# Reordering the second of nine steps in part two of a fused four-block kernel: square layers around the output projection, chunk by chunk, and the norms of x3 placed differently

## What was changed

TensorE, ScalarE and VectorE get an order of their own for the second step. On TensorE all of layer m comes ahead of project_o. Layer n is computed by output chunks (column_n: the four contributions to one PSUM bank in a row, one release for each), two of them between project_o and turn_h, one ahead of mlp_out and one behind it. ScalarE takes m0 to m3 ahead of the squares of h, n0 ahead of hT, n1 behind it, and copies the scan's second quarter there. VectorE finishes the scan of tile 2 and computes x3's norms ahead of the sums of the scan's first half. A second Ring has the new order with the same banks. One constant changes in the step before: AT_X, the number of scan operations of tile 1 ahead of tile 0's x3 norms, goes from 58 to 54. The work itself is the same.

```diff
+        ring2_second = Ring(None, [(A2, f"{n}{c}") for c in range(HC) for n in "ab"] + [(A2, f"m{c}") for c in range(HC)]
+                            + [(A1, "wo"), (A2, "n0"), (A2, "n1"), (A1, "hT")] + [(A1, f"{n}{c}") for c in range(HC) for n in "gu"]
+                            + [(A2, "n2"), (A1, "fo"), (A2, "n3"), (A2, "y"), (A1, "x3T")], place2)
...
# TensorE
+            def column_n(t, turn, c):
+                wait_free(f"n{c}", turn)
+                for k in range(HC):
+                    pe.wait_ge(a2_act, CREDIT + A2.emptied(f"m{k}", t))
+                    last = pe.matmul(ps[:, ring2.bank(f"n{c}"), :], f_h2[:, k, c * P:(c + 1) * P], hid_b[:, k, :],
+                                     start=(k == 0), stop=(k == HC - 1))
+                last.then_inc(a2_ready, 1)
...
+            def second_step(before):
+                now = {A1: 1, A2: 0}
+                turn = (now, before, ring2_second)
+                gates_ab(0, turn)
+                for k in range(HC):
+                    layer_m(0, turn, k)
+                project_o(1, turn)
+                column_n(0, turn, 0)
+                column_n(0, turn, 1)
+                turn_h(1, turn)
+                gates_gu(1, turn)
+                column_n(0, turn, 2)
+                mlp_out(1, turn)
+                column_n(0, turn, 3)
+                last_out(0, turn, lambda: turn_x3(1, turn, 1))
+                return now
...
-            now = step(1, 0, 0, now, 1, 3)
+            now = second_step(now)
...
# ScalarE
+            def second_step():
+                take_ab(0, 0)
+                take_ab(0, 1)
+                keep_history(1, 1, 3)
+                place_behind(1, 1, 3)
+                take_ab(0, 2)
+                take_ab(0, 3)
+                keep_history(2, 0, 0)
+                place_behind(2, 0, 0)
+                for c in range(HC):
+                    take_m(0, c)
+                square_h(1)
+                take_n(0, 0)
+                take2(A1, "hT", 1, hn_T).then_inc(a1_act, 1)
+                keep_history(2, 0, 1)
+                place_behind(2, 0, 1)
+                take_n(0, 1)
+                for c in range(HC):
+                    take_gu(1, 0, c)
+                keep_history(2, 0, 2)
+                place_behind(2, 0, 2)
+                take_n(0, 2)
+                keep_history(2, 0, 3)
+                take_n(0, 3)
+                apply_x3(1, 1)
+                take2(A1, "x3T", 1, x3_T).then_inc(a1_act, 1)
+                place_behind(2, 0, 3)
...
-            step(2, 1, 0, None, 0, True, 1)
+            second_step()
...
# VectorE
+                if x3_ahead:
+                    further(DVE_SCAN)
+                    norm_x3(mlp, 1 - h, Order(v, ln3_done, DVE_LN, mlp, CREDIT))
                 if scanned is not None:
                     upto(AT_S if mlp is not None else AT_FIRST)
                     for r in range(CH):
                         sum_out(scanned, 0, r)
                         further(2)
                 further(DVE_SCAN)
-                if mlp is not None and not early_x3:
+                if mlp is not None and not early_x3 and not x3_ahead:
                     norm_x3(mlp, 1 - h, Order(v, ln3_done, DVE_LN, mlp, CREDIT))
...
-            step(2, 1, None, 0)
+            step(2, 1, None, 0, False, True)
...
-AT_Y, AT_H_FIRST, AT_H, AT_X, AT_S, AT_FIRST = 4, 21, 26, 58, 60, 44
+AT_Y, AT_H_FIRST, AT_H, AT_X, AT_S, AT_FIRST = 4, 21, 26, 54, 60, 44
```

More of the change, by code:

```diff
@@ L457, in build @@
                      (A2, "y", 5), (A1, "x3T", 4)])
-        ring2 = Ring(None, [(hand, use) for hand, use, _ in turns2], {use: bank for _, use, bank in turns2})
+        place2 = {use: bank for _, use, bank in turns2}
+        ring2 = Ring(None, [(hand, use) for hand, use, _ in turns2], place2)
+        ring2_second = Ring(None, [(A2, f"{n}{c}") for c in range(HC) for n in "ab"] + [(A2, f"m{c}") for c in range(HC)]
+                            + [(A1, "wo"), (A2, "n0"), (A2, "n1"), (A1, "hT")] + [(A1, f"{n}{c}") for c in range(HC) for n in "gu"]
+                            + [(A2, "n2"), (A1, "fo"), (A2, "n3"), (A2, "y"), (A1, "x3T")], place2)
         y_banks = [ring2.bank("y"), ring2.bank("n0")]
@@ L1540, in _, with wait_free @@
             pe.wait_ge(g_act, CREDIT + B * len(G.order))
+            def wait_free(use, turn):
+                now, before, ring = turn
+                ring.wait_free(pe, use, now, before)
             def transposes2(use, turn, srcs):
-                ring2.wait_free(pe, use, *turn)
+                wait_free(use, turn)
                 bank = ps[:, ring2.bank(use), :]
@@ L1550, in project_o @@
                 pe.wait_ge(o_loaded, CREDIT + (t + 1) * 16)
-                ring2.wait_free(pe, "wo", *turn)
+                wait_free("wo", turn)
                 bank = ps[:, ring2.bank("wo"), :]
@@ L1580, in square_layer @@
                     if k == 0:
-                        ring2.wait_free(pe, f"{n}{c}", *turn)
+                        wait_free(f"{n}{c}", turn)
                     last = pe.matmul(ps[:, ring2.bank(f"{n}{c}"), :], w[:, k, c * P:(c + 1) * P], src[:, k, :],
@@ L1617, in last_out_halves @@
             def last_out_halves(t, turn):
-                ring2.wait_free(pe, "y", *turn)
+                wait_free("y", turn)
                 for half in range(2):
@@ L1627, in last_out_halves, with step @@
                     last.then_inc(a2_ready, 1)
-            def step(mlp, last, h, before, o_at=0, h_at=2):
+            def step(mlp, last, h, before):
                 now = {hand: t for hand, t in ((A1, mlp), (A2, last)) if t is not None}
-                turn = (now, before)
+                turn = (now, before, ring2)
                 if last is not None:
@@ L1639, in step @@
                         layer_m(last, turn, k)
-                    if mlp is not None and k == o_at:
+                    if mlp is not None and k == 0:
                         project_o(mlp, turn)
@@ L1643, in step @@
                             idle_matmuls(24, 5)
-                    if mlp is not None and k == h_at:
+                    if mlp is not None and k == 2:
                         turn_h(mlp, turn)
@@ L1979, in place_behind, with step @@
                     place_wv(t + 1, 1 - h, q - 2)
-            def step(scanned, mlp, last, done, h, more=True, behind=None):
+            def second_step():
[25 more added lines that the diff above has]
+                place_behind(2, 0, 3)
+            def step(scanned, mlp, last, done, h, more=True):
                 if last is not None:
@@ L1984, in step @@
                         take_ab(last, c)
-                        if c == 1 and behind is not None:
-                            keep_history(behind, 1 - h, 3)
-                            place_behind(behind, 1 - h, 3)
                 if scanned is not None:
@@ L2694, in norm_last, with step @@
                 o.end('DVE_LN4')
-            def step(scanned, mlp, done, h, early_x3=False):
+            def step(scanned, mlp, done, h, early_x3=False, x3_ahead=False):
                 further = upto = lambda n: None
```

## What the kernel has to compute

```python
# block 3: delta-rule attention with a gated MLP
o = delta_rule(q, k, v, beta).reshape(B, S, D)     # a scan over the tokens
h = hidden_states + o @ Wo
y = rmsnorm(h, ln2)
h = h + jax.nn.silu(y @ Wg) * (y @ Wu) @ Wd        # D = 128, hidden 512
x3 = _layernorm(x2 + h)
# block 4
h = jax.nn.silu(_tlin(x, w1_w, w1_s)) * _tlin(x, w2_w, w2_s)    # 128 -> 512
h = jax.nn.gelu(_tlin(h, h1_w, h1_s))              # 512 -> 512, layer "m"
h = jax.nn.gelu(_tlin(h, h2_w, h2_s))              # 512 -> 512, layer "n"
x4 = _layernorm(x3 + _tlin(h, w3_w, w3_s))
```

## The kernel as it stood

| | |
|---|---|
| time, median of 3 runs | 1262.46 us (1262.18 to 1263.49) |
| profiled execution | 1262.32 us, its span 1260.6 us |
| PE busy | 1123.2 us (89%) |
| DVE busy | 938.1 us (74%) |
| ACT busy | 624.2 us (50%) |
| POOL busy | 443.2 us (35%) |
| chain that ended last | PE 68%, DVE 18%, ACT 7%, issue 5% |
| granted TensorE clock, mean | 0.949 |

### One profiled run, no edit

One profiled execution on the slowest core, in us unless ns is written; L12 is line 12 of the kernel. 1 busy time (PEld: TensorE's weight loads), 2 busy tenths in 40 slices (PEclk: granted clock), 3 DMA queues, 4 the chain that ended last, 5 costly groups with the idle time before them and its releaser, 6 DMA issues.

```text
span 1260.6 us, 19062 instructions
## 1 busy us (share of the span) xinstructions
PE 1123.2 (89%) x6017; PEld 593.1 (47%) x6017; DVE 938.1 (74%) x2152; ACT 624.2 (50%) x1233; POOL 443.2 (35%) x576
## 2 busy tenths in 40 slices
PE   5989999999999999999999920588999999999997
PEld 2434455554554445635546510343545545555453
DVE  5647637666687887878987999998889898897131
ACT  1160744736637456375384512334665575565542
POOL 3040321302345154262530002443745637546310
PEclk8989999999999998999999965699999999999999
DMA  4221020221322313313212654302022021110000
GB/s 119 77 85 43 28 91 10 87 69 34 118 63 90 104 35 117 79 61 118 62 38 64 169 143 128 80 10 53 18 53 61 18 61 48 22 33 9 17 9 9
DMA packets 85107, 79.83 MB, mean 63 GB/s; under 512 B 42128, under 2 KB 62736, under 8 KB 83024
## 3 DMA queue, kind: packets, MB, share of 16 engines
q1 hardware_dynamic: 84768, 78.88, 22.5%
q10 hardware_dynamic: 272, 0.13, 0.0%
HBM read 43.17 MB, written 35.00 MB: 62 GB/s over the span
## 4 chain that ended last, share of the span: by engine, by line
PE 68%; DVE 18%; ACT 7%; issue 5%; POOL 1%; DMA 1%; SPq 1%; ACTq 0%; DVEq 0%; POOLq 0%
PE ps L1582 15%; PE ps L1563 8%; PE ps L1059 6%; PE ps L1133 5%; PE ps L1094 5%; PE ps L1104 4%; PE ps L1097 3%; PE ps L1120 3%; PE ps L1573 3%; ACT arena L1719 2%; DVE arena L2190 2%; PE ps L1210 2%; PE ps L1200 2%; ACT arena L1692 2%; PE ps L1162 2%
## 5 line engine op out<-in xcount | busy, mean ns | idle before, releaser
L2190 DVE TENSOR_REDUCE arena<-ps 128x4 f32<-128x512 f32 (+2 forms) x192 | 198.0, 1042 | 49.0 <-PE ps L1097 47.5
L1582 PE MATMUL ps<-arena,late 128*128 128x512 f32 x512 | 226.8, 595 | 0.3 <-ACT arena L1913 0.3
L1692 ACT ACTIVATE arena<-ps 128x512 f32<-128x512 f32 (+2 forms) x196 | 106.8, 568 | 225.1 <-PE ps L1059 113.2
L1719 ACT ACTIVATE arena<-ps 128x1024 f32<-128x1024 f32 (+3 forms) x256 | 169.0, 711 | 33.9 <-PE ps L1120 32.7
L869 POOL TENSOR_SCALAR_AFFINE_SELECT arena<-arena 128x512 f32<-128x512 f32 x128 | 89.5, 702 | 234.8 <-ACT arena L1719 234.8
L1582 PEld LDWEIGHTS ps<-arena,late 128*128 128x128 f32 x512 | 96.2, 191 | 114.3 <-issue 111.9
L975 POOL TENSOR_TENSOR arena<-arena 128x256 f32<-128x256 f32 x128 | 93.4, 730 | 131.5 <-issue 88.7
L1913 ACT ACTIVATE arena<-ps,f_s 128x512 f32<-128x512 f32 x128 | 83.2, 688 | 108.7 <-PE ps L1582 98.6
L1563 PE MATMUL ps<-arena,late 128*128 128x512 f32 x256 | 114.9, 601 | 2.1 <-ACT arena L1913 2.1
L1104 PE MATMUL ps<-mask_qk,ident_b 128*128 128x512 bf16 x349 | 94.6, 397 | 14.4 <-DVE arena L2632 14.4
L1059 PE MATMUL ps<-ident,arena 128*128 128x128 f32 (+1 forms) x576 | 92.5, 295 | 11.5 <-ACT arena L1692 7.0
(11 more groups left out here) (235 smaller groups left out, 1871.8 us busy)
## 6 DMA issues: line engine op xcount, KB each, us to landing
qr<-q_rep SPq DMA_DIRECT2D x16, 512.0 KB, 4.0
kr<-k_rep SPq DMA_DIRECT2D x16, 512.0 KB, 4.8
scan_d<-late SPq DMA_DIRECT2D x6, 1104.0 KB
arena<-scan_d SPq DMA_DIRECT2D x12, 552.0 KB, 6.7
q_rep<-hilo SPq DMA_DIRECT2D x24, 256.0 KB, 3.0
k_rep<-hilo SPq DMA_DIRECT2D x24, 256.0 KB, 3.2
proj_d<-arena SPq DMA_DIRECT2D x8, 768.0 KB, 5.1
late<-proj_d SPq DMA_DIRECT2D x6, 768.0 KB, 4.4
```

Of the source, the lines that this page charges most:

```text
L1582: last = pe.matmul(ps[:, ring2.bank(f"{n}{c}"), :], w[:, k, c * P:(c + 1) * P], src[:, k, :], start=(k == 0), stop=(k == HC - 1))
L1692: return act.activation(dst, src(ps[:, bank, :]), func, **kw)
L1719: act.activation(prob[:, gg % 2, 2 * pr:2 * pr + 2, p_off[jt]:p_off[jt] + w], ps[:, bank:bank + 2, 0:w], ACT.Exp).then_inc(p_taken, 1)
L2190: v.tensor_reduce(heads[:, 2 * pr:2 * pr + 2, gs[0]:gs[-1] + 1], ps[:, at:at + 2, 0:len(gs) * w].rearrange("p q (n w) -> p q n w", w=w), X ...
```

## Forecast, written ahead of the run

Time was set by when TensorE reaches its gapless steps and whether VectorE keeps ahead; VectorE's smaller gain counts: 2.1 + 1.6 + 3.3 - 1.2 = 5.8 us, giving 1256.7 us, range 1253.8 to 1260.2.

## On the chip

The kernel needs nearly the same time, 0.2% less.

The changed kernel took 1260.80 us (median of 20 runs, 1257.20 to 1262.58), the kernel before 1262.96 us (20 runs, 1261.57 to 1265.95). The ratio is 0.998, 95% interval 0.9973 to 0.9987: shorter by 2.2 us, some 0.2%, a small difference but clear of the noise, where 5.8 us had been forecast.

What follows compares the result with a forecast made beforehand.

Steps and rivals of the forecast that it cites:

- the norms moved ahead of the sums: Second step, VectorE: x3's norms of tile 1 ahead of the first-half sums cover a wait of 3.32 us.
- an earlier copy: Second step: copying the scan's second quarter earlier removes 1.59 us of VectorE's waits.
- new waits: Second step, VectorE: about 0.6 us for wo and 0.6 us for fo come back as a loss.
- The norms of tile 0 four scan operations sooner: Step before the second: AT_X moves tile 0's norms up, so the gates start 2.1 us sooner.
- the lower of the two cases: VectorE's 3.62 us wait for tile 1's products shrinks by 2.1 us, not nearly all as with gates at full clock.
- All of layer m over the outputs' trip through DRAM, and two chunks of layer n over h's norm: Second step, TensorE: layer m covers the 4.15 us wait for the scan's outputs; n0 and n1 cover h's norm.
- VectorE's smaller gain: Third step: VectorE gains only 5.8 us against TensorE's some 9 us, so TensorE gives about 3 us back by waiting.
- The steady steps: Six TensorE steps of 51.0 us from 906 us, without a gap, carry the remaining 5.8 us to the end.

## Review

### Why the prediction got the direction right and the size wrong

**The main cause.** The forecast was 5.8 us faster; it came to 2.2 us (ratio 0.998, interval 0.9973 to 0.9987). What was won came from the constant that starts tile 0's norms four scan operations sooner: alone in the kernel before it gave a ratio of 0.9975. What is missing is contention between VectorE and GpSimd in the norms of tile 1 that the change had moved. With GpSimd's products of the scan's third quarter held back until these norms were done, and nothing else altered, two additions of four elements fell from 1.93 and 3.31 us to 1.14 and 0.15 us, and the kernel took 1256.74 us, a ratio of 0.9944 to the kernel before it in the same series (1264.38 us); by the ratios that is 4.5 us less than the changed kernel, by the traces 4.4.

**The step that failed: the norms moved ahead of the sums were to cover a wait of 3.32 us and to take no longer than before.** VectorE's gain was added up as 2.1 us for the constant, 1.6 us for an earlier copy, 3.3 us for the norms in their new place, less 1.2 us for new waits. That takes the norms to be as long in the new place as in the old one, and has no term for what they meet there. In the new place GpSimd was at its products, which it had not been for most of the norms before: the program lets it wait for the norms ahead of the fourth quarter. From the residual addition to the last operation the norms took 9.3 us (890.95 to 900.26) instead of 4.7 (899.24 to 903.93), so the missing term is 4.6 us. The sign of it stood in the trace of the kernel before. Its timeline of VectorE:

```profile
900.86 0.49 DVE L2096 TENSOR_TENSOR slot_T<-arena 128x4 f32<-128x4 f32 x1
901.27 0.15 DVE L2097 TENSOR_TENSOR slot_T<-arena 128x4 f32<-128x4 f32 x1
```

and of GpSimd:

```profile
900.88 0.44 POOL L977 TENSOR_TENSOR arena<-e_w,arena 128x128 f32<-128x128 f32 x1
```

One addition took three times as long as the next, and ended when GpSimd's last product did (901.35 and 901.32 us). It was the same hold-up on a small scale, and it stood again in the five steps after it (0.47 to 0.49 us each, at 951.30 us for one). Near the end of the same trace three more operations on four elements with two SBUF inputs took 1.19, 1.20 and 1.18 us (at 1217.99, 1219.21 and 1220.64 us) beside four GpSimd products of 5.29 us together. The Trainium skill, page "SBUF — State Buffer", section "Who interferes with whom", says that a VectorE instruction with two inputs in SBUF contends with GpSimd instructions that read SBUF, and that one with at most one SBUF input outside the 2-port modes does not; this case's trace agrees, since the scan's products with one input in PSUM (0.61 to 0.63 us) and the batch-norm statistics (0.87 us for four) kept their lengths beside GpSimd's work while the two additions did not. The same page of the Trainium skill, section "SBUF: two separate sides", has the port pair taken for a whole instruction by whoever starts first; here the wait was longer than one instruction, 3.31 us across GpSimd products of 0.29 to 0.73 us each. No run shows the ports themselves; what the runs show is that the additions were long only beside GpSimd's products.

**The norms ahead of the sums as a gain: wrong.** The forecast was that the norms would fill VectorE's wait of 3.32 us for GpSimd's products. The wait went, but into the additions. With the norms put back behind the sums, x3 was turned at the same time (83.7 us after tile 0's projection, against 83.6), the projection of the third step waited no longer for the outputs (1.54 us in the changed kernel), and the kernel took 1258.41 us, a ratio of 0.9953. VectorE is better off waiting for products with the sums done than held in an addition with the sums to come.

**The norms of tile 0 four scan operations sooner: right, and worth more than its 2.1 us.** That alone, in the kernel before, gave 1260.69 us, a ratio of 0.9975 (0.9962 to 0.9988), and 3.08 us in the traces. The forecast named how: TensorE waited 0.99 us instead of 3.10 for x3, so the gates took 7.13 us instead of 8.72, and VectorE's wait of 3.62 us for tile 1's products fell away altogether. The sum counted only 2.1 us of that wait, the lower of the two cases that the text gave. The forecast set the 8.72 us beside 6.87, and a projection of 1.59 us beside 0.89; the smaller figures are from the chain of waits, the larger from the timeline, where the same work at full clock takes 7.13 and 1.05 us. So the lower clock cost the gates 1.6 us, about what the wait of 3.62 exceeds 2.1 by. The granted clock shows it, in a table of stretches of the kernel before (length, busy time of PE, PEld, DVE, ACT and POOL, granted clock, DMA share, GB/s):

```profile
843.00:846.70 3.70, 0.71 (x5) 0.47 (x5) 3.55 (x9) 2.25 (x5) 2.96 (x7) 0.97 0.00 0
846.70:849.00 2.30, 2.30 (x3) 1.12 (x4) 2.27 (x5) 0.18 (x1) 1.07 (x2) 0.50 0.01 4
```

and of the changed kernel:

```profile
844.00:846.70 2.70, 1.03 (x7) 0.44 (x5) 2.56 (x6) 1.88 (x5) 2.70 (x7) 1.00 0.00 0
846.70:849.00 2.30, 2.30 (x6) 1.10 (x7) 2.27 (x5) 0.99 (x2) 1.11 (x3) 1.00 0.00 0
```

After the wait of 3.10 us the clock was at 0.50, the level of 1.2 GHz, over these 2.3 us at the start of the gates; after 0.98 us of waiting it was at 1.00, that is 2.4 GHz.

**All of layer m over the outputs' trip through DRAM, and two chunks of layer n over h's norm: right, but no time came of it.** The wait of 4.15 us and the slower projection behind it (1.59 us) are gone, and TensorE works from 846.68 us with one wait of 0.69 us until it waits 5.83 us for x3. During and after that wait its clock was at 0.50 (from 900 to 906 us), and the products right behind the turn of x3 took 3.62 us (1.95 in the kernel before). The new order alone, with that constant as in the kernel before, took 1263.17 us, a ratio of 0.9995 (0.9982 to 1.0008) to the kernel before: nothing that can be measured. So the direction of the whole forecast came out right by the constant; the reordering that was to bring most of the gain brought none.

**That VectorE's smaller gain is what counts: right.** By the forecast TensorE would be 9 us ahead at x3's turn and VectorE 5.8. It was 5.8 us for TensorE (89.46 us after tile 0's projection before, 83.62 after) and 2.9 us for VectorE at the last sum of tile 2's outputs (95.70 and 92.85). The two sums, in VectorE's timeline of the kernel before and of the changed one:

```profile
910.97 0.94 DVE L2632 TENSOR_REDUCE arena<-arena 128x64 f32<-128x768 f32 x1
```

```profile
910.29 0.94 DVE L2693 TENSOR_REDUCE arena<-arena 128x64 f32<-128x768 f32 x1
```

VectorE's account: 3.6 + 1.6 + 3.3 us of waits gone, 0.7 us of a new one where 1.2 had been forecast, 4.6 us more in the additions than before, which makes 3.2; the other 0.3 us lies in small differences that were not followed up. So two terms came out 2 us better than forecast and hid part of the missing 4.6.

Where TensorE is not late itself, VectorE's lead at that last sum is the gain of the whole kernel, in the traces: 6.53 us against 6.54 with GpSimd's third quarter held, 3.09 against 3.08 with the constant alone, and with the new order alone VectorE was 0.87 us late and the kernel 0.88. In the changed kernel 2.2 of the 2.9 us reached the end: the store of the summed outputs took 3.55 us until the load was issued (911.26 to 914.81), 2.15 us before (911.94 to 914.09), and the projection waited for just that load, 1.54 us. Why the store took longer in this execution is open; it was 2.01 us in the run with the third quarter held and 3.48 us in the one with the norms behind the sums. In that last one VectorE led by 5.8 us, the kernel gained 3.9, and the projection and the turn of h did not wait: there TensorE was the later one, after 5.12 us of waiting for x3.

**The steady steps carry the rest to the end: right.** From the turn of h in the third step to the last output product all six kernels took 322.1 to 322.2 us.

### What to carry to other kernels

A duration read at one place of the program is not the price at another: before an operation of VectorE with two SBUF inputs is moved, look at what GpSimd does in the new place, and look in the old trace for outliers of it (0.49 us among operations of 0.16). Such time was counted as busy here, so no list of waits showed it; a tiny operation that takes microseconds did. Where a change has several parts, run each alone: here one constant held the whole gain, and the large reordering none until GpSimd was held back.

### What the runs showed of the hardware

- VectorE's addition of 128x4 elements with both inputs in SBUF lasted 0.16 to 0.17 us with GpSimd idle and up to 3.31 us beside a row of GpSimd products. In the changed kernel one ended about where one product gave way to the next (894.5 us) and the next one only when they were all done (897.74), though single products took 0.29 to 0.74 us. The run of the new order alone has the same two lengths, 1.92 and 3.31 us.
- TensorE's granted clock was at 0.50 after waits of 3.10 and 5.83 us and stayed at 1.00 after one of 0.98 us.
- The same instruction ahead of the change started up to 4.2 us apart in profiled executions (tile 0's projection at 814.23 to 818.38 us), so for differences of 2 us a common event has to be the zero.
- The store of 256 KB of summed outputs took 2.0 to 2.2 us until the load behind it was issued in four of the six profiled executions and 3.5 us in two; why is open.
